# A two-layer transformer kernel on one core: the second layer's first maxima and first expert move into the first layer, and the last projections and all but one attention output become units inside the second layer's loop

**Profiler page.** One profiled execution on the slowest core, in us unless ns is written; L12 is line 12 of the kernel. 1 busy time (PEld: TensorE's weight loads), 2 busy tenths in 40 slices (PEclk: granted clock), 3 DMA queues, 4 the chain that ended last, 5 costly groups with the idle time before them and its releaser, 6 DMA issues. The chain is left out here.

```text
span 1509.0 us, 23197 instructions
## 1 busy us (share of the span) xinstructions
PE 1328.2 (88%) x8136; PEld 759.5 (50%) x8144; DVE 1017.6 (67%) x2380; ACT 825.8 (55%) x1236; POOL 731.6 (48%) x853
## 2 busy tenths in 40 slices
PE   3887888888888883599999999999999999999977
PEld 2343344444334441266666666565666566666645
DVE  4565665756565641378887878787877888787843
ACT  2455475665656551165665656665656566565640
POOL 4243354635544433465565555554654655554540
PEclk7688798989888886599999999999999999999997
DMA  5222232424233122401010010010110100000003
GB/s 164 64 67 75 85 94 85 126 65 131 69 118 95 52 65 72 126 19 46 24 47 30 26 51 26 30 46 30 33 44 26 45 24 26 30 26 19 15 28 107
DMA packets 54258, 88.62 MB, mean 59 GB/s; under 512 B 9944, under 2 KB 20701, under 8 KB 54143
## 3 DMA queue, kind: packets, MB, share of 16 engines
q1 hardware_dynamic: 52990, 86.61, 18.3%
q10 hardware_dynamic: 1152, 0.52, 0.1%
HBM read 41.69 MB, written 44.31 MB: 57 GB/s over the span
## 5 line engine op out<-in xcount | busy, mean ns | idle before, releaser
L1140 POOL TENSOR_TENSOR a_h_lo<-a_h,a_h_hi 128x512 fp32r<-128x512 f32 x256 | 328.9, 1285 | 163.1 <-ACT a_h_hi L1187 162.2
L649 DVE TENSOR_REDUCE l_mx<-bank_pair 128x2 f32<-128x1024 f32 (+3 forms) x256 | 203.3, 820 | 169.8 <-PE bank_pair L888 169.0
L130 PE MATMUL bank_pair<-st 24*128 24x512 f32 (+3 forms) x1024 | 213.0, 404 | 78.6 <-ACT l_E L734 43.7
L1249 DVE SCALAR_TENSOR_TENSOR a_h<-a_h,bank_pair 128x512 f32<-128x512 f32 x256 | 175.6, 686 | 140.2 <-ACT a_h L1183 140.2
L165 DVE CUSTOM_DVE_ANT_0 bank_pair<-bank_pair,mask 128x512 f32<-128x512 f32 (+3 forms) x512 | 238.2, 517 | 6.5 <-PE bank_pair L130 6.4
L1187 ACT ACTIVATE a_h_hi<-a_h 128x512 fp32r<-128x512 f32 x256 | 161.6, 631 | 132.1 <-DVE a_h L1255 129.0
L1194 ACT ACTIVATE a_E<-bank_pair 128x1024 f32<-128x1024 f32 (+1 forms) x192 | 169.7, 884 | 115.7 <-PE bank_pair L137 115.7
L734 ACT ACTIVATE l_E<-bank_pair 128x1024 f32<-128x1024 f32 (+1 forms) x192 | 168.4, 878 | 107.9 <-PE bank_pair L137 107.8
L130 PEld LDWEIGHTS bank_pair<-st 24*128 24x128 f32 x1024 | 108.3, 196 | 219.7 <-issue 179.9
L189 POOL TENSOR_SCALAR_AFFINE_SELECT l_E<-l_E 128x256 f32<-128x256 f32 (+1 forms) x192 | 98.3, 515 | 212.7 <-ACT l_E L734 212.7
L189 POOL TENSOR_SCALAR_AFFINE_SELECT a_E<-a_E 128x256 f32<-128x256 f32 (+1 forms) x192 | 94.7, 493 | 217.5 <-ACT a_E L1194 217.5
(11 more groups left out here) (133 smaller groups left out, 2199.8 us busy)
## 6 DMA issues: line engine op xcount, KB each, us to landing
st<-stack_d SPq DMA_DIRECT2D x256, 96.0 KB
stack_d<-l_q_k_hi SPq DMA_DIRECT2D x64, 256.0 KB, 3.1
stack_d<-l_q_k_lo SPq DMA_DIRECT2D x32, 256.0 KB, 3.4
o_d<-l_O SPq DMA_DIRECT2D x32, 256.0 KB, 2.1
o_d<-a_O SPq DMA_DIRECT2D x32, 256.0 KB, 2.0
l_at<-o_d SPq DMA_DIRECT2D x8, 256.0 KB, 3.5
l_share<-rden_d SPq DMA_DIRECT2D x8, 256.0 KB, 3.3
a_wst<-wg_in SPq DMA_DIRECT2D x8, 256.0 KB, 2.9
```

The source lines that it names most:

```text
L130: return nc.tensor.matmul(bank[:, col:col + w], st[rows, 0, bass.ts(t, P)], st[rows, 1, 0:w], start=first, stop=last)
L649: ins = nc.vector.tensor_reduce(out, pair[:, :, col:col + width(kb)], AX.X, ALU.max)
L1140: nc.gpsimd.tensor_tensor(h_lo[:, q % RH, :], h[:, q % RH, :], h_hi[:, q % RH, :].bitcast(F32), ALU.subtract).then_inc(h_lo_ready, 1)
L1249: nc.vector.scalar_tensor_tensor(hq, hq, 1.0, g_bank[:, :], ALU.add, ALU.mult).then_inc(silu_ready, 1)
```

**Timings so far.**

| what | value |
|---|---|
| time, median of three (lowest, highest) | 1507.65 us (1501.61, 1509.05) |
| the profiled execution: its own time, its span | 1510.67 us, 1509.0 us |
| busy over the span: PE, DVE, ACT, POOL | 88%, 67%, 55%, 48% |
| first gate matmul of the second layer | 636.33 us |
| last down matmuls, the last values-by-probabilities | 1461.5 us, 1462.4 us |
| last store of attention outputs issued | 1465.46 us |
| granted TensorE clock 100 to 500 us; 650 to 1450 us | 0.82 to 0.92; 1.00 |
| PE, DVE, ACT, POOL busy in 1000 to 1100 us | 98.2, 80.4, 61.8, 54.6 us |
| PE busy in 590 to 600, 600 to 610, 610 to 620 us | 1.2, 2.5, 4.9 us |
| a store of one quad's attention output, issue to landing | 2.0 us |

**Task.**

```python
x = L0_attn_encodings
xn = _layernorm(x, axis=-1)
x = x + _L0_attn_ref(xn, ...) + _L0_ffn_ref(xn, ...)   # softmax attention; block-quantised 128-512-128 with exact gelu
xn = _layernorm(x, axis=-1)
x = x + _L1_attn_ref(xn, ...) + _L1_ffn_ref(xn, ...)
return x

# the second layer's feed-forward part: all 8 experts, for every row
def expert_step(acc, w):
    wg, wu, wd = w
    h = jax.nn.silu(x @ wg) * (x @ wu)
    return (acc + h @ wd, None)
```

**Change tried.**

`layer0` ends at step 32 instead of 38. In step 31 it also takes the scores, the maxima and the maxima rows of the second layer's quad 0, and in steps 22 to 29 it loads expert 0 and splits it into high and low parts (on ScalarE and GpSimd), then loads expert 1. What steps 33 to 38 did is now in `LATE`: sixteen units, each placed behind the maxima rows of a quad of the second layer, in the second score bank (`late_bank`): two transposes (X), two query, two key and two value projections (Q, K, V), and eight attention outputs (A). A 0 is the first layer's output of batch 7, A 1 to A 7 are the second layer's outputs of batches 0 to 6, which `finish` did before; each has its own load of the sums, an inversion on VectorE, a store and a spread load of the inverse, a division on GpSimd, four matmuls and an addition into x. `finish` is left with the experts' sums of all batches and the attention output of batch 7. The accumulator is written, not added to, by the first expert, so its clearing goes. Buffers that both blocks use are shared (`Kept`).

```diff
--- before.py
+++ after.py
...
-FIRST, WQ, FIRST_LOADS, SMALL_LOADS, PART_STORES = -7, 2, 4, 14, 16 * 6
-STACK_LOADS, MAX_LOADS = 16 * HEADS_A_QUAD, 16 * MROWS
+FIRST, WQ, FIRST_LOADS, SMALL_LOADS, PART_STORES = -7, 2, 4, 15, 16 * 6
+STACK_LOADS, MAX_LOADS, EXPERT_LOADS = 16 * HEADS_A_QUAD, 16 * MROWS, 48
+SPLIT_AT = (24, 26, 28)
+SEL_AT = 25
...
+        attend_moe(nc, xs, xT, acc, (wg, wu, wd), pairs, banks, (ident, identr, mask, V, nm), stacks, st_d, o_d, rden_d, kept)
+        finish(nc, xs, acc, ident, sel, banks, kept.wo[1], o_d[1], out)
...
-    for g in range(FIRST, QUADS + 7):
+    for g in range(FIRST, QUADS + 1):
...
+            put(("S", g + 1, n), 0 <= g + 1 <= QUADS)
...
+                if g == SPLIT_AT[0] - 2:
+                    load_expert(sp, wst, experts, 0, expert_in)
+                if g == SPLIT_AT[2] + 1:
+                    sp.wait_ge(expert_lo, 3)
+                    load_expert(sp, wst, experts, 1, expert_in)
             for done in parts_out:
-                sp.wait_ge(done, PART_STORES * B)
+                sp.wait_ge(done, PART_STORES * (B - 1))
+            for slot, done in enumerate(stack_in):
+                sp.wait_ge(done, STACK_LOADS * ((QUADS + 2 - slot) // STACKS + 1))
+            sp.wait_ge(mrow_in, MAX_LOADS * (QUADS + 1))
+            for slot, done in enumerate(o_out):
+                sp.wait_ge(done, 16 * (QUADS // 2 - slot))
+            sp.wait_ge(expert_in, 2 * EXPERT_LOADS)
...
-                if g == QUADS:
+                if g in SPLIT_AT:
+                    m = SPLIT_AT.index(g)
+                    pool.wait_ge(expert_hi, m + 1)
+                    nc.gpsimd.tensor_tensor(w_lo[:, m, :], wst[:, m, :], w_hi[:, m, :].bitcast(F32), ALU.subtract).then_inc(expert_lo, 1)
+                if g == SEL_AT:
                     sel_setup()
...
+                if g in SPLIT_AT:
+                    m = SPLIT_AT.index(g)
+                    act.wait_ge(expert_in, EXPERT_LOADS)
+                    nc.scalar.activation(w_hi[:, m, :], wst[:, m, :], ACT.Copy).then_inc(expert_hi, 1)
...
+LATE = {0: ("X", 6), 1: ("A", 0), 2: ("X", 7), 3: ("Q", 6), 4: ("K", 6), 5: ("A", 1), 6: ("V", 6), 7: ("Q", 7), 8: ("K", 7), 9: ("A", 2),
+        10: ("V", 7), 13: ("A", 3), 17: ("A", 4), 21: ("A", 5), 25: ("A", 6), 29: ("A", 7)}
+LATE_STORES = 16 * 3
+LATE_TURN = {unit: i + 1 for i, unit in enumerate(LATE[g] for g in sorted(LATE))}
...
+        M_bank, late_bank = S_banks
+
+        def batch_of(k):
+            return B - 1 if k == 0 else k - 1
...
-            load_stacks(sp, stacks, st_d, 0, stack_in[0])
-            load_expert(0)
-            for g in range(1, STACKS):
-                load_stacks(sp, stacks, st_d, g, stack_in[g % STACKS])
-            sp.wait_ge(w_lo_ready, 3)
-            load_expert(1)
+            def load_attention(k):
+                y, o = batch_of(k), o_ds[min(k, 1)]
+                if k > 0:
+                    for done in o_out:
+                        sp.wait_ge(done, 16 * (QUADS_A_BATCH // 2) * k)
+                    sp.wait_ge(rden_ready, k)
+                    sp.wait_ge(late_ready, LATE_TURN["A", k - 1])
+                else:
+                    sp.wait_ge(o_last, 16)
+                sp.dma_start(den[:, :], o[y, :, HD, :].rearrange("h (s c) -> h s c", s=P // HEADS)).then_inc(den_in, 16)
+                sp.dma_start(at[:, :], o[y, :, 0:HD, :]).then_inc(at_in, 16)
+                sp.wait_ge(rden_ready, k + 1)
+                sp.dma_start(rden_d[y].rearrange("h (s c) -> (h s) c", s=P // HEADS), rden[:, :]).then_inc(rden_out, 16)
+                sp.wait_ge(rden_out, 16 * (k + 1))
+                sp.dma_start(share[:, :], rden_d[y].unsqueeze(1).to_broadcast([HEADS, HD, N])).then_inc(share_in, 16)
...
+            store_outputs(sp, o_ds[0], O, QUADS - 1, o_last)
+            load_stacks(sp, stacks, st_d, 3, stack_in[3])
+            load_attention(0)
             for g in range(QUADS):
-                sp.wait_ge(mrow_ready, g + 1)
-                load_maxima(sp, stacks, ms, g, mrow_in)
-                if g > 0 and g - 1 + STACKS < QUADS:
+                if g > 0:
+                    sp.wait_ge(mrow_ready, g)
+                    load_maxima(sp, stacks, ms, g, mrow_in)
+                if g > 0 and g + 3 < QUADS:
                     sp.wait_ge(T_ready, UNITS_A_QUAD * g)
-                    load_stacks(sp, stacks, st_d, g - 1 + STACKS, stack_in[(g - 1) % STACKS])
+                    if (g + 3) // QUADS_A_BATCH >= 6:
+                        sp.wait_ge(parts_out, 4 * LATE_STORES)
+                    load_stacks(sp, stacks, st_d, g + 3, stack_in[(g + 3) % STACKS])
                 if g > 0:
                     sp.wait_ge(O_copied, g)
                     store_outputs(sp, o_d, O, g - 1, o_out[(g - 1) % 2])
                 x = 2 * g // B + 2
                 if 2 * g % B == 2 and x < EXPERTS:
-                    sp.wait_ge(w_lo_ready, 3 * x)
-                    load_expert(x)
+                    sp.wait_ge(w_lo_ready, 3 * (x - 1))
+                    load_expert(sp, wst, experts, x, w_in)
+                kind, b = LATE.get(g - 1, ("", 0))
+                if kind in ("Q", "K"):
+                    store_parts(kind, b)
+                kind, b = LATE.get(g + 1, ("", 0))
+                if kind == "A" and b > 0:
+                    load_attention(b)
...
+            def rest_of_late(kind, b):
+                pool.wait_ge(late_read, LATE_TURN[kind, b])
+                if kind == "X":
+                    nc.gpsimd.tensor_tensor(xT[1][:, bass.ts(b, N)], xnT[b][:, :], xT[0][:, bass.ts(b, N)].bitcast(F32),
+                                            ALU.subtract).then_inc(xlo_ready, 1)
+                else:
+                    nc.gpsimd.tensor_tensor(qk_lo[:, :], qk32[:, :], qk_hi[:, :].bitcast(F32), ALU.subtract).then_inc(qk_lo_ready, 1)
+
+            def normalize():
+                pool.wait_ge(var_ready, 1)
+                nc.gpsimd.tensor_tensor(kept.rstd[:, :], kept.veps[:, :], kept.minus_half[:, :], ALU.pow).then_inc(rstd_ready, 1)
+                pool.wait_ge(rstd_ready, 1)
+                pool.wait_ge(late_ready, LATE_TURN["X", 6])
+                for t in range(NT):
+                    ins = nc.gpsimd.tensor_scalar(kept.xn[:, t, :], xs[:, bass.ds(7 * N + t * D, D)], kept.mv[:, t, 0:1],
+                                                  kept.rstd[:, t:t + 1], ALU.subtract, ALU.mult)
+                ins.then_inc(xn_ready, 1)
+
+            def divide(k):
+                pool.wait_ge(at_in, 16 * (k + 1))
+                pool.wait_ge(share_in, 16 * (k + 1))
+                nc.gpsimd.tensor_tensor(at[:, :], at[:, :], share[:, :], ALU.mult).then_inc(atT_ready, 1)
...
+                    if not odd and n == 0 and done[0] in ("X", "Q", "K"):
+                        rest_of_late(*done)
+                    if not odd and n == 2 and due[0] == "A":
+                        divide(due[1])
+                    if odd and n == 0 and due == ("X", 7):
+                        normalize()
...
+            def read_late(kind, b):
+                act.wait_ge(late_ready, LATE_TURN[kind, b])
+                if kind == "X":
+                    nc.scalar.activation(xnT[b][:, :], late_bank, ACT.Copy)
+                    nc.scalar.activation(xT[0][:, bass.ts(b, N)], late_bank, ACT.Copy).then_inc(late_read, 1)
+                elif kind == "V":
+                    heads = V[:, bass.ds(b * NT * HEADS * (HD + 1), NT * HEADS * (HD + 1))].rearrange("p (h d) -> p h d", d=HD + 1)
+                    nc.scalar.activation(heads[:, :, 0:HD], late_bank.rearrange("p (h d) -> p h d", d=HD), ACT.Copy).then_inc(late_read, 1)
+                else:
+                    before = 2 * (b - 6) + "QK".index(kind)
+                    if before > 0:
+                        act.wait_ge(parts_out, LATE_STORES * before)
+                        act.wait_ge(qk_lo_ready, before)
+                    args = {"scale": scale} if kind == "Q" else {}
+                    nc.scalar.activation(qk32[:, :], late_bank, ACT.Copy, **args)
+                    nc.scalar.activation(qk_hi[:, :], late_bank, ACT.Copy, **args).then_inc(late_read, 1)
...
+                    if odd and n == NC - 1 and g in LATE and LATE[g][0] != "A":
+                        read_late(*LATE[g])
...
+            def invert(k):
+                dve.wait_ge(den_in, 16 * (k + 1))
+                if k > 0:
+                    dve.wait_ge(rden_out, 16 * k)
+                    nc.vector.tensor_scalar(den[:, :], den[:, :], DEN_EPS, None, ALU.add).then_inc(eps_added, 1)
+                    dve.wait_ge(eps_added, k)
+                nc.vector.reciprocal(rden[:, :], den[:, :]).then_inc(rden_ready, 1)
+
+            def add_attention(k):
+                x_b = xs[:, bass.ts(batch_of(k), N)]
+                dve.wait_ge(late_ready, LATE_TURN["A", k])
+                nc.vector.tensor_tensor(x_b, late_bank, x_b, ALU.add).then_inc(late_read, 1)
...
```

(116 more changed lines are left out.)

175 lines of the change are left out of this document (102 added, 73 removed).

**Forecast.** The prediction took the serial tail between the layers and the serial end as the bounds where the change acts. Gains of 67 us less 33 us given back made 34 us less: 1474 us, range 1458 to 1492 us.

**After the run.** Faster: a run takes 2.3% less time than it did.

The changed kernel takes 1470.61 us (median of four, 1468.33 to 1471.9), against 1506.48 us for the kernel before in the same series: a ratio of 0.9766, 95% interval 0.974 to 0.9792, or 36 us less. In a second series it took 1466.18 us (median of six) with a ratio of 0.9711 (0.9673 to 0.9749). It was the shortest of its four and the profiled execution of the kernel before was longer than its median, so their spans lie 42.4 us apart where the medians lie 36 us apart.

What follows compares the result with a forecast made beforehand.

Steps and rivals of the forecast that it cites:

- serial border: Between the layers: first gate matmul of the second layer moves from 636.3 to about 586 us, 50 us gained.
- serial end: After the last output store: sums needing no attention output start at once, 17 us less of 43.5 us.
- the price: Given back, mainly inside the second layer's loop: added matmuls, inversions and smaller costs, 33 us in all.
- 9 for the rest: ScalarE's two reads of each late bank, the layer norm on GpSimd and the expert's split: about 9 us together.
- matmul term: Second layer's loop: eight attention outputs at about 1.04 us each and eight units of like size, about 15 us of PE.
- inversion term: VectorE in the loop: waiting for sums plus 0.55 us reciprocal delays silu; PE loses perhaps 1.3 us, seven times: 9 us.
- where 4 were forecast: First layer, step 31: it gains a quad's scores and maxima, about 4 us, an estimate.
- The strongest case for a slower kernel: Stalls around sixteen late units lower the clock, some 5 us at half speed each: 1516 us; chance of slower 0.04.

**Why the prediction was right, and where its terms were off.**

The forecast of 1474 us (1458 to 1492) held: 1470.61 us were measured, 36 us less where 34 were forecast. Its mechanism, a serial border and a serial end removed at some price inside the second layer's loop, is what the traces show, but its terms for the end and for the price were mis-sized. Part of the close number is luck: the price was put at 33 us, of which 15 for the matmuls of the sixteen moved units, 9 for the seven inversions and 9 for the rest, and 28 were measured, because a matmul term that was too high and an inversion term that was half of what it cost offset each other.

**The main cause is the border between the layers.** The first gate matmul of the second layer moved from 636.33 to 587.24 us, 49.1 us; forecast were 50. Before, the layer norm of batch 6 ended at 581.6 us. From there it took 38.7 us through the last attention output, layer norm, projections and the landing of their stores until the second block's queue issued its first load at 620.35 us, then 4.1 us for the first stack of queries and keys and 11.9 us for the first quad's maxima (a quad is four heads of one batch, the step of the attention). The rows of the kernel before:

```profile
620.35 1.54 SPq L103 DMA_DIRECT2D st<-stack_d  x4
624.46 0.79 PE L130 MATMUL bank_pair<-st 24*128 24x512 f32 x2 [9.58 <-DMA st<-stack_d]
```

After, the gate follows the layer norm by 0.35 us. The first layer grew by 5.2 us in this pair of traces, where 4 were forecast, but six executions of the same first layer end between 580.4 and 586.9 us, so this term is neither borne out nor refuted, and against the one trace of the kernel before the border's gain lies between 49 and 56 us. Putting the first maxima back alone moved the first gate to 594.65 us and the time to 1477.08 us. Their chain is 11.9 us long there, 7.4 us of the 49 net in these two traces; the rest, some 42 us, is the tail of late projections, the output of batch 7 and the loads, which no run splits further.

**What the moved tail costs.** The loop runs from the first gate to the last copy of an attention output. With the seven second-layer outputs put back into the last block, and only the nine units of the old tail left in the loop, it took 832.9 us, against 828.5 before: 4.4 us net for nine units, 7.2 us in the stretch that holds them less 2.8 us by which the later quads are shorter than before, for a reason that stays open. The prediction priced the matmuls of all sixteen late units at about 1 us each. Each output's four matmuls do take 1.1 us in the traces, yet the quads that hold them grew by only 0.6 us. So work added to an engine that is busy 98% of the time, with modelled ends of its matmuls, was not paid in full.

**The end.** From the last copy of an attention output to the end it took 44.1 us before and 22.8 us after, 21.3 us less; forecast were 17. The first result store is issued 5.3 us behind the last attention store, where it took 18.4 us before, and the issue of the eight stores takes 14.65 us instead of 22.91.

**The inversion was the term that failed.** The prediction took VectorE's wait for the sums and 0.55 us of reciprocal as the price, about 1.3 us of TensorE's time for each of seven, 9 us. Against the kernel with the seven outputs put back, having them in the loop cost 23.6 us there, 19.2 of it in the seven quads with an inversion, and the wait is not the reason: with the loads of the sums left out the loop still took 855.1 us, against 856.6. The changed kernel's trace shows what is. In an inversion quad, VectorE, GpSimd and the first matmul that waits for silu:

```profile
1038.65 0.41 DVE L1404 TENSOR_SCALAR a_den<-a_den 128x64 f32<-128x64 f32 x1
...
1039.10 0.55 DVE L1406 RECIPROCAL a_rden<-a_den 128x64 f32<-128x64 f32 x1
...
1040.24 0.64 POOL L191 TENSOR_SCALAR_AFFINE_SELECT E<-E 128x512 f32<-128x512 f32 x1
...
1041.74 1.28 POOL L1229 TENSOR_TENSOR a_h_lo<-a_h,a_h_hi 128x512 fp32r<-128x512 f32 x1 [0.86 <-ACT a_h_hi L1301]
1041.81 1.25 DVE L179 TENSOR_SCALAR nm<-mx 128x16 fp32r<-128x16 f32 x1
...
1042.98 1.27 POOL L1234 TENSOR_TENSOR a_w_lo<-wst,a_w_hi 128x512 fp32r<-128x512 f32 x1
1043.09 1.19 DVE L184 SCALAR_TENSOR_TENSOR nm<-mx,nm 128x16 fp32r<-128x16 f32 x1
...
1044.92 0.50 PE L1522 MATMUL bank_pair<-xT_hi,w_hi 128*128 128x512 f32 x1 [1.72 <-DVE a_h L1383]
```

The two operations of the inversion, some 0.9 us, push VectorE's stream back, and with it GpSimd's subtraction, which needs VectorE's result. What does not move along is GpSimd's causal cut (L191). With the outputs put back it keeps GpSimd busy until 0.19 us behind the start of the negation of the maxima, so the subtraction can only start after the negation. In the inversion quad the cut is over at 1040.88 us, the subtraction starts as soon as its input is there, and the negation starts 0.07 us behind it, ends with it, and takes 1.25 us instead of 0.21. The negation's second step (L184) is as long as in most other quads, 1.19 against 1.22 us, but now behind a second GpSimd operation. The inversion's own addition (L1404) took 0.28 to 0.42 us in the six quads where a GpSimd operation had begun before it and 0.20 us in the one where GpSimd was idle. The first step of the negation is that long in each of the eight quads with an inversion, that of the first layer's output included, and in no other; with the seven outputs put back only that first one is left, and it alone shows the long negation. Behind it silu is late, and TensorE waits 1.7 us for it where it waited 0.3 us at most. The quad, measured from one copy of an attention output to the next, grows by 1.8 us (26.26 to 28.04). The Trainium skill's page "SBUF — State Buffer", section "Who interferes with whom", has VectorE and GpSimd share one pair of SBUF ports as an exclusive lock, which a `tensor_scalar` can want in its two-port mode and whoever issues first keeps for the whole instruction. The trace agrees: 0.21 us ahead of the subtraction, 1.25 us behind it. Putting the inversion behind the fourth unit of its pair instead of the first, where VectorE has no maxima to take, removed the late negation in all of them, brought TensorE's wait for silu from 19.4 to 7.3 us, the loop from 856.6 to 842.8 us and the time to 1452.33 us. That edit moves the wait and both operations together; how much of its 13.8 us is the late negation alone was not measured by itself. It also brought a new wait of 6.0 us in all, for the load of the maxima, which the DMA queue now issues behind the inverse.

**The clock.** The strongest case for a slower kernel was that the stalls would pull the clock down around all sixteen units, up to a time of 1516 us. It did happen, but in three places: at 716.3, 825.5 and 938.2 us the granted clock fell from 2.4 to 1.2 GHz for 3.4, 6.8 and 3.4 us, during or right behind a TensorE wait for silu of 1.49, 2.12 and 1.70 us, which ended at 716.77, 826.31 and 938.08 us. That makes those three intervals 1 to 3 us longer than the later ones at about 28 us. Waits of 1.6 to 1.7 us that ended at 612, 1045, 1150 and 1256 us were followed by no fall, so such a wait can come before a fall and need not. In a second execution of the same kernel the clock fell in five of seven quads with such a wait. The Trainium skill's page "TensorE: Matmul & The Clock Gate", section "A second HAM failure mode: psum-queue depth-cycling", tells of a kernel whose short idle times between groups of matmuls sent the clock up and down. This case's traces agree in part: here the falls follow single waits of 1.5 us and more, some 100 us apart. With the outputs put back one such wait is left in the loop, 1.6 us in the quad with the first layer's output; the clock did not fall behind it in one execution and fell for 3.4 us in the other.

**Was moving the seven outputs worth it?** Not as the change placed them. It saved 19 to 21 us at the end and cost 24 to 28 in the loop. Put back, the kernel took 1456.92 us, and in a series with the changed kernel 1459.76 against 1466.18 us. The direction is the same in both pairs of traces (2.5 and 8.1 us for loop and end together); the size, between 3 and 14 us, stays open, since the first layer alone moves by up to 7 us from one execution to the next. The answer hangs on where the inversion stands, though: with it behind the fourth unit, loop and end together took 864.5 us, against 876.9 and 873.6 us with the outputs put back, so there the seven outputs are worth 9 to 12 us by the traces. The medians, 1452.33 and 1456.92 us in one series, point the same way, with intervals that overlap.

**What to carry to other kernels.**

A serial tail between two stages is worth its whole length when its pieces fit between the units of the next stage: here nine pieces cost 4.4 us net, and about 42 us at the border went away with them and the loads. Before putting work into a tuned loop, look not only at the engine's share but at which short VectorE instructions just slip in ahead of a long one on GpSimd. Here a shift of 0.9 us lost that race in every quad that had it. Put the new work where the engine has a gap of its own, and price a moved piece on both sides, since what the end gains the loop can take back.

**What was not expected of the hardware.**

- A VectorE `tensor_scalar` on 128x16 values took 0.21 us ahead of a GpSimd subtraction of 128x512 and 1.25 us when it started 0.07 us behind it, ending with it. A `tensor_scalar` on 128x64 values took 0.20 us with GpSimd idle and up to 0.77 us behind a GpSimd operation.
- The border between the blocks itself cost 0.35 us where no transfer had been under way for the last microseconds. Before, 4.6 us lay between the last GpSimd operation and the next block's first load, with stores of that operation's result still under way.
- In a loop that was otherwise 97% busy, a single TensorE wait of 1.5 to 2.2 us came with 3.4 to 6.8 us at half the clock in three of seven quads with such a wait in one execution of the changed kernel, in five of seven in another, and in six of seven with the first maxima put back.
- Six executions of the same first layer reached its end up to 6.6 us apart (580.4 to 586.9 us), which is more than several of the differences between medians here.
